# Step 0 of a routed feed-forward tower: spreading the first pair's gates with TensorE instead of through device memory

**Profiler page.** The page is one execution under the profiler, slowest core; times in us unless marked ns, Lnnn a source line. Parts: engine busy times, 40 slices in busy tenths (PEclk is TensorE's granted clock), DMA queues, the critical chain, the costliest instruction groups (busy, mean ns, idle before and its releaser), DMA issues.

```text
span 248.1 us, 5974 instructions
## 1 busy us (share of the span) xinstructions
PE 211.6 (85%) x2394; PEld 88.3 (36%) x2398; DVE 159.6 (64%) x331; ACT 106.6 (43%) x188; POOL 77.8 (31%) x122
## 2 busy tenths in 40 slices
PE   0477876699899989998986889999999999998892
PEld 0354533034433433334542424434342523232210
DVE  3424673236795794798379498879889785928161
ACT  1228631123353353351245346555655555454530
POOL 4000465243352263303554307170625323201010
PEclk9999999569979988999999999999999999999997
DMA  7632399999698689710010669677663919384751
GB/s 144 147 121 53 81 223 239 262 264 260 178 260 209 174 225 262 194 68 18 3 42 4 168 154 213 137 161 162 164 156 103 210 53 242 77 215 104 180 132 42
DMA packets 26282, 37.85 MB, mean 153 GB/s; under 512 B 15888, under 2 KB 17104, under 8 KB 26256
## 3 DMA queue, kind: packets, MB, share of 16 engines
q1 hardware_dynamic: 19376, 19.92, 33.6%
q0 software_dynamic: 5216, 16.98, 26.4%
q10 hardware_dynamic: 1664, 0.58, 1.2%
HBM read 17.79 MB, written 2.83 MB: 83 GB/s over the span
## 4 chain that ended last, share of the span: by engine, by line
PE 60%; DVE 13%; DMA 9%; issue 9%; ACT 5%; POOL 2%; POOLq 1%; SPq 0%; DVEq 0%; ACTq 0%
PE PS L662 11%; PE PS L686 10%; PE PS L826 8%; PE PS L815 7%; PE PS L800 7%; DMA G<-Gs 5%; PE PS L746 3%; DVE Htab L954 2%; PE PS L698 2%; PE PS L837 2%; DMA WB<-gate_scratch 2%; ACT OT L566 2%; DMA cst<-consts 2%; PE PS L610 1%; PE PS L757 1%
## 5 line engine op out<-in xcount | busy, mean ns | idle before, releaser
L229 POOL DMA_DIRECT2D G<-Gs x64 | 33.6, 530 | 63.1 <-ACT Gs L472 56.8
L662 PE MATMUL PS<-A,BD 32*32 32x256 f32 x1024 | 35.8, 410 | 9.7 <-ACT Gs L472 6.4
L1071 DVE SCALAR_TENSOR_TENSOR H2g<-PS,nb_s,WB 128x1024 f32<-128x1024 f32 x24 | 30.8, 1283 | 13.6 <-PE PS L815 10.9
L488 ACT ACTIVATE H<-PS,b_s 128x512 f32<-128x512 f32 x48 | 30.2, 679 | 11.8 <-PE PS L800 11.8
L998 DVE COPY Gs<-PS 128x512 f32<-128x512 f32 x32 | 20.9, 686 | 21.0 <-PE PS L662 12.0
L686 PE MATMUL PS<-G,cnt 128*64 128x512 f32 x128 | 33.6, 662 | 0.0
L472 ACT ACTIVATE Gs<-PS 128x512 f32<-128x512 f32 x32 | 17.6, 595 | 33.3 <-PE PS L662 29.4
L400 POOL TENSOR_TENSOR GP<-GG,GP 32x512 fp32r<-32x512 f32 x8 | 10.2, 1269 | 66.2 <-ACT GP L504 66.2
L800 PE MATMUL PS<-X,W1s 64*128 64x512 f32 x96 | 27.1, 641 | 1.3 <-ACT H L488 1.3
L815 PE MATMUL PS<-H,W2s 64*64 64x512 f32 x192 | 26.1, 614 | 1.5 <-DVE H2g L1071 1.5
L826 PE MATMUL PS<-H2g,W3s 128*64 128x512 f32 x96 | 25.7, 616 | 0.9 <-DVE Y L1132 0.5
(11 more groups left out here) (114 smaller groups left out, 289.1 us busy)
## 6 DMA issues: line engine op xcount, KB each, us to landing
G<-Gs POOLq DMA_DIRECT2D x64, 256.0 KB, 6.5
WB<-gate_scratch SPq DMA_DIRECT2D x48, 256.0 KB, 5.3
xb<-ids_scratch SPq DMA_DIRECT2D x8, 256.0 KB, 3.8
h_out<-Y SPq DMA_DIRECT2D x8, 256.0 KB, 2.7
GG<-gate_scratch SPq DMA_DIRECT2D x64, 12.0 KB
vo_scratch<-VOs SPq DMA_DIRECT2D x2, 256.0 KB, 2.1
VOr<-vo_scratch SPq DMA_DIRECT2D x4, 128.0 KB, 3.1
wk_s<-wk SPq DMA_DIRECT2D x2, 128.0 KB, 5.0
```

The costliest lines, as they stand in the source:

```text
L229: eng.dma_start(G2[half % G2_RING][first::8, :, :], Gs[n % GS_RING][:, m, :]).then_inc(sent[n % GS_RING][m], 16)
L488: ins = act.activation(H1[q][:, u * HT:(u + 1) * HT], PS[:, B_L1 + u, :], ACT.Relu, bias=b1_s[:, u, q:q + 1])
L662: ins = pe.matmul(PS[32 * x:32 * x + 32, B_G + i, w * NV:(w + 1) * NV], BD[n % BD_RING][rows, x].rearrange("p c f -> p (c f)")[:, w::2], A ...
L1071: dve.scalar_tensor_tensor(out=H2g[q][:], in0=two_banks(l2_bank(q)), scalar=nb2_s[:, q:q + 1], in1=WB[s % RING][:, q, :], op0=ALU.max, op1 ...
```

**Starting point.**

| | us |
|---|---|
| median of three runs | 247.37 (247.05 to 250.84) |
| the profiled execution | 249.88 |
| span of the profile in it | 248.1 |
| TensorE busy | 211.6 (85%) |
| VectorE busy | 159.6 (64%) |
| ScalarE busy | 106.6 (43%) |
| GpSimd busy | 77.8 (31%) |

**Task.**

```python
rh = jax.nn.relu(features @ router_w1 + router_b1)
expert_logits = jax.nn.softmax(rh @ router_w2 + router_b2, axis=-1)
top_w, top_i = jax.lax.top_k(expert_logits, TOP_K)
routing_weights = jax.nn.softmax(top_w, axis=-1)
h1 = jax.nn.relu(jnp.einsum('bsd,edh->bseh', features, expert_w1) + expert_b1)
h2 = jax.nn.relu(jnp.einsum('bseh,ehf->bsef', h1, expert_w2) + expert_b2)
expert_out = jnp.einsum('bsef,efo->bseo', h2, expert_w3) + expert_b3
sel = jnp.take_along_axis(expert_out, top_i[:, :, :, None], axis=2)
combined = jnp.sum(sel * routing_weights[..., None], axis=2)
```

**Change tried.** For step 0 and pair 0 only, the gates are spread over the partitions on TensorE: a matmul whose weights are one gate column repeated 64 times and whose moving operand is the identity puts, for 128 tokens, each token's gate into all 64 partitions. Sixteen such matmuls (two banks of 512 tokens, four groups of 128 tokens, two experts) fill B_Y and B_H; ScalarE copies both banks into WB[0][:, 0], and VectorE takes the product in two halves of 512 tokens (`gate2_first`). The two WB loads of pair 0 in step 0 are no longer issued. GT and the other loads stay.

Around it the order of pass 0 and 1 changes. On TensorE the three calls of layer 1 of step 0 and `layer2(0, 0)` move into pass 0, in the place of seven `keep_warm` matmuls (three and four); `hidden(1)` comes after the spread. On ScalarE the relu calls of step 0 move with them, and an Exp on a constant is issued before `rows_out(0)`. On VectorE `centre(2)` comes before the first product, `one_hot_ids(3)` after it, and `variance(2)` moves into pass 1, behind `rank_experts(1)`.

```diff
+        def wb_count(s, q):
+
+            return 32 * (s // RING + 1 - (s % RING == 0 and q == 0))
...
-                    for q in range(PAIRS):
+                    for q in range(i == 0, PAIRS):
                         for e in range(2):
...
             take_h(1)
+            act.wait_ge(const_ready, 1)
+            act.activation(rt[:, 5, :], mhalf[:], ACT.Exp)
             rows_out(0)
             squares(1)
             hidden_out(0)
+            relu1(0, 0)
...
-                if a and not b:
-                    gates_out(i)
+                if i == 0:
+                    gates_out(0)
+                    for u in range(2):
+                        act.wait_ge(over_ps, u + 1)
+                        act.activation(WB[0][:, 0, u * HT:(u + 1) * HT], PS[:, (B_Y, B_H)[u], :], ACT.Copy)\
+                           .then_inc(over_sb, 1)
+                    hidden_out(1)
...
+            def gates_over(u):
+
+                if u == 1:
+                    pe.wait_ge(gt_sb, 1)
+                for j in range(4):
+                    for e in range(2):
+                        ins = pe.matmul(PS[e * D:(e + 1) * D, (B_Y, B_H)[u], j * P:(j + 1) * P],
+                                        gate[:, 4 * u + j, e:e + 1].broadcast_to([P, D]), ident,
+                                        start=True, stop=True, skip_group_check=True)
+                ins.then_inc(over_ps, 1)
...
-            keep_warm(3)
+            layer1(0, 0)
...
+                if i == 0:
+                    layer1(0, 1)
+                    layer2(0, 0)
+                    turn_rows(1)
+                    turn_gates(0)
+                    gates_over(0)
+                    gates_over(1)
+                    hidden(1)
+                    layer1(0, 2)
+                    continue
...
+            def gate2_first():
+
+                dve.wait_ge(l2_ps, 1)
+                for u in range(2):
+                    dve.wait_ge(over_sb, u + 1)
+                    ins = dve.scalar_tensor_tensor(out=H2g[0][:, u * HT:(u + 1) * HT], in0=PS[:, B_L2 + u, :],
+                                                   scalar=nb2_s[:, 0:1], in1=WB[0][:, 0, u * HT:(u + 1) * HT],
+                                                   op0=ALU.max, op1=ALU.mult)
+                ins.then_inc(h2_sb, 1)
...
-                if b:
+                if s == 0:
+                    variance(2)
+                if s > 0:
                     gate2(s, 0)
...
+                if i == 0:
+                    centre(2)
+                    gate2_first()
+                    one_hot_ids(3)
+                    continue
```

More of the change, by code:

```diff
@@ L202, in build @@
         gg_ld = [sem(f"gg_ld{i}") for i in range(RING)]
+        over_ps, over_sb = sem("over_ps"), sem("over_sb")
         gg_zero, gp_hi, gp_ready = sem("gg_zero"), sem("gp_hi"), sem("gp_ready")
@@ L321, in _ @@
                         for q in range(PAIRS):
-                            sp.wait_ge(wb_ld[i % RING][q], 32 * (i // RING))
+                            if wb_count(i - RING, q):
+                                sp.wait_ge(wb_ld[i % RING][q], wb_count(i - RING, q))
                         sp.wait_ge(gg_ld[i % RING], 128 * (i // RING))
@@ L537, in _ @@
             hidden_out(0)
+            relu1(0, 0)
             for i in range(STEPS + LAG):
                 a, b, s, ahead = i < STEPS, i >= LAG, i - LAG, i + 1 < STEPS
+                if s == 0:
+                    relu1(0, 2)
                 if a:
@@ L546, in _ @@
                     take_h(i + 2)
+                if i == 0:
+                    relu1(0, 1)
                 if a:
@@ L555, in _ @@
                     gates_hi(s)
-                if 0 <= s + 1 < STEPS:
+                if 1 <= s + 1 < STEPS:
                     relu1(s + 1, 0)
@@ L566, in _ @@
                     act.activation(OT[:], PS[:, B_Y, :], ACT.Copy).then_inc(ot_sb, 1)
-                if ahead:
+                if b and ahead:
                     hidden_out(i + 1)
@@ L740, in gather @@
                     pe.wait_ge(gt_sb, i - 2)
+                if i == 3:
+                    pe.wait_ge(over_sb, 2)
                 high = upper(Htab[:])[:, :, i * TB:(i + 1) * TB].rearrange("p k b f -> p k (b f)")
@@ L858, in _ @@
                     gather(i + 2)
-                if b:
-                    layer1(s, 2)
[L861 to L868, removed]
+                if i == 0:
[8 more added lines that the diff above has]
+                    continue
+                if s > 0:
+                    layer1(s, 2)
+                layer2(s, 1)
+                layer3(s, 0)
+                if a:
+                    turn_gates(i)
+                layer2(s, 2)
+                if s + 1 < STEPS:
                     layer1(s + 1, 0)
-                if b:
-                    layer3(s, 1)
+                layer3(s, 1)
                 if ahead:
                     turn_rows(i + 1)
[L874 to L877, removed]
+                layer3(s, 2)
                 if ahead:
                     hidden(i + 1)
-                if b:
-                    turn_out(s)
+                turn_out(s)
         @block.vector
@@ L1067, in gate2 @@
                 dve.wait_ge(l2_ps, PAIRS * s + q + 1)
-                dve.wait_ge(wb_ld[s % RING][q], 32 * (s // RING + 1))
+                dve.wait_ge(wb_ld[s % RING][q], wb_count(s, q))
                 if s >= 1 and q == 0:
@@ L1157, in _ @@
                     gates(i)
[L1158 to L1162, removed]
+                if i == 0:
+                    centre(2)
+                    gate2_first()
+                    one_hot_ids(3)
+                    continue
+                gate2(s, 1)
+                if ahead:
+                    normalise(i + 1)
+                gate2(s, 2)
                 if i + 2 < STEPS:
```

**Forecast.** It took TensorE as the bound, full after 157 us, with slack where step 0 changes into step 1. turn_gates(1) at 144.1 instead of 145.65 gave 1.5 us off the 247.37 us median: 245.9 us, range 244.5 to 248.4.

**Outcome.** The kernel now needs 1.1% less time.

The changed kernel takes 244.5 us (median of 4 runs, 243.99 to 245.85), the kernel before 247.49 us beside it (4 runs, 247.05 to 250.84). The ratio is 0.9885 with a 95% interval of 0.985 to 0.992: 2.0 to 3.7 us faster, which is less than 2%. A second comparison of 6 and 11 runs gave 0.9839 (0.9757 to 0.9921). The ratios leave out, on both sides, executions more than 1.5% above the fastest of the same kernel; the medians count them all. The forecast of 245.9 us is 1.4 us too slow. The profiled execution of the changed kernel took 244.02 us, its span 242.2.

A forecast was written before the change was run, and what follows sets the result against it.

The forecast's parts named there:

- The place and the chain: Step 0 into step 1: spread, hidden(1), layer1(0,2), router(1), ranking and gates(1) lead to turn_gates(1), TensorE waiting 1.1 us there.
- the sum: Times added from turn_gates(0) through spread, router(1), ranking and gates(1): turn_gates(1) at 144.1 against 145.65, gain 1.5 us.
- spread, one bank: On TensorE after turn_gates(0), eight float32 matmuls per 512 tokens: 1.2 us a bank, 2.4 us for both.
- The rule on weight loads: Skill's rule for TensorE: weight loads overlap running matmuls only where row groups differ, making a bank a sum, not a maximum.
- rival 2: Spread on TensorE: weights and columns one after the other, 2.2 us a bank, 247.9 us, no difference; chance 0.15.
- Loads: Step 0's queue: two fewer WB issues bring GG 1.24 us sooner, GP ready at 148.3, 0.7 us to spare.
- Rival 3: At L830: GG lands no sooner than before, TensorE waits 0.5 us for GP; gain 1.0, 246.4 us; chance 0.07.
- First layers moved ahead: TensorE, in place of keep_warm fillers: step 0's layer1(0,0), layer1(0,1) and layer2(0,0) fit idle time and cost nothing.
- Exp table: ScalarE: the 1.28 us table load moves into 3.75 us idle before X, costs nothing; unmoved, the first Exp is pushed back.
- Rival 1: Whole TensorE gap goes: bank 1.0 us, ranking chain closer, 2.7 us gained, 244.7 us; chance 0.15.
- the 4.72 us: TensorE's useless time around step 0 into step 1, gaps 1.02, 0.30, 1.12, 1.47 plus 0.81 us fillers: the change's limit.
- Rival 4: Between turn_gates(0) and hidden(1): spread runs record by record, 3.5 us a bank, 3.1 us slower, 250.5 us; chance 0.10.

The follow-up runs named there:

- before again: The kernel before, unchanged, profiled a second time: stage time 33.55 us, whole 249.55 us.
- router early: Changed kernel with hidden(1) ahead of the spread's second bank and router(1) before layer1(0,2), run twice: stage 31.80 and 31.03 us, whole 244.35 and 247.62 us.
- order alone, fillers in the gap: Changed kernel without the spread, all six WB loads issued, 16 fillers in TensorE's wait for the first gate product: stage 33.40 us, whole 251.1 us.

**Why the prediction was right, and where not.**

*The place and the chain: right.* The forecast put the bound of the changed stage at spread, hidden(1), router(1), ranking, gates(1), turn_gates(1), with TensorE waiting for VectorE there. The trace shows the spread at its head, the ranking and the gates at its end, a gap of 0.79 us (forecast 1.1), and the doubled spread moves the stage by all it adds. Between spread and ranking the profile's chain goes the other way, over the second bank's copy, the half product and the one-hots; the forecast had that way free at 139.3, 0.1 us ahead of the router's. Both ways came out at 138.87, so the router alone was not the bound. With 3.59 us (134.47 - 130.88) added to the changed kernel's times, the steps of the sum stand so:

| step | forecast | measured | lag to forecast |
|---|---|---|---|
| spread, one bank | 1.2 | 0.96 | |
| first product done | 138.4 | 138.08 | -0.3 |
| router(1) starts | 138.75 | 138.21 | -0.54 |
| ranking of step 1 | 139.4 | 138.87 | -0.53 |
| gates(1) ready | 143.96 | 143.27 | -0.69 |
| turn_gates(1) | 144.1 | 143.33 | -0.77 |

*The term that was mis-sized: the spread.* "I take 1.2 us per bank, near the loads' row" is the largest error, 0.48 us of the 0.77. The other bound, the contraction's columns, 0.94 us, was the price: 0.96. The weight loads, 1.25 us by the router's row, add nothing that can be seen: the router's 0.155 us a record is not what a weight load costs when 128 columns of other matmuls run beside it. The rest are small: hidden(1) 0.57 us for 0.64, 0.16 us in VectorE's work from ranking to gates (4.40 for 4.56), and the release of turn_gates(1), 0.06 for 0.16.

*The rule on weight loads.* Here each matmul uses all 128 rows, and 16 loads with 16 x 128 columns took 0.96 us, where loads and columns in turn would be 2.2. So the serial reading (rival 2) is refuted by the row. The Trainium skill (TensorE: Matmul & The Clock Gate, section on packing small matmuls) also lets a load go ahead when it goes to a background weight buffer, which the prediction left out; 0.96 us agrees with that, and not with the rule that only differing row groups overlap.

*Loads: right in outcome, wrong in size.* GG was to come 1.24 us sooner, the pace of the issues; it came 2.1 us sooner, since the loads land some 1.1 us apart and not 0.62. GP was to have 0.7 us to spare and had 0.77. The forecast looked at GG alone; with the two loads kept VectorE also waited for the WB loads of pairs 1 and 2. Rival 3 (a transfer takes the wait over) was a real danger, at 0.5 us too cheap: TensorE wants GP 0.8 us sooner than forecast, so its own condition, GG no sooner than before, costs 1.3 us (the estimate above), and with the two loads kept it was 2.35, the whole gain, in the one execution. It didn't come because the loads were left out.

*First layers moved ahead: half right.* They cost nothing, as said: on the common clock the transposes start at 133.71, as before. The sum counts on the room they make (TensorE at turn_gates(1) by 143.0), but does not say what the gain would be without it, and reads as if the spread alone brought it. The spread in the old order gives 0.54 us: without the moved layers TensorE has no room left.

*Exp table.* The move costs nothing, as said. Without it the table load comes behind relu1(0,0), and that has no effect on the stage time (31.20).

*Rivals 1 and 4.* Rival 1 named the right price (1.0 us a bank, "the ranking chain runs closer") and 2.7 us; the stage gained 2.26. Its limit did not hold as worked out: TensorE still waits 0.86 and 0.79 us, and the 4.72 us leave out the 0.82 us of fillers and the 0.58 us of waiting ahead of router(0), where layer1(0,0) went. So "all that this change can take" was too low. Rival 4 (record by record) fell with the 0.96 us.

*The whole time.* 2.26 us off 247.37 would be 245.1; the median after is 244.5, which is the lower end of the stated range. The difference of 0.6 us lies within the scatter of the rest of the program (97.4 to 99.0 us behind the stage, 6.8 us ahead of it), so that the median came out there and not higher or lower is chance; the 2.26 us of the stage are what the forecast's 1.5 is to be held against.

**What to carry to other kernels.**

A detour through memory is worth removing only together with what stands in its shadow: the work that the bound engine must do meanwhile has to be moved ahead, and the transfers that were queued behind must still arrive in time. Here the order alone gave nothing, the shorter queue alone nothing, the spread with the shorter queue 0.5 of 2.3 us, and the spread with the new order but two loads ahead in the queue nothing in its one run. Price a new form of matmul by the row with the same contraction and output shape first, and only then by its weight loads. Where two kernels differ in one stage, compare that stage between two fixed instructions, since the rest of the program may differ by more than the edit.

**What the runs showed of the hardware.**

- Behind a gap of 4.66 us on TensorE the granted clock was 0.50, and the next two calls took 1.98 and 1.57 us, not 1.09 and 1.08; with fillers in that gap it was 1.00. A long gap is not the only place of it: in "before again" the clock was 0.57 from 136 to 140 us, behind a gap of 1.12 us that the first run of the same kernel had too, at 1.00. There layer1(0,1) and layer2(0,0) took 1.95 and 1.91 us, and the stage was only 0.11 us longer, since VectorE's product waits 2.64 us for its load there anyway. The changed kernel has no gap above 0.86 us in this place and held 1.00, so the lost fillers cost it nothing.
- A broadcast load of 256 KB lands some 1.1 us after the one ahead of it in the queue, though SyncE issues one every 0.62 us. Two such loads ahead put GG off by 2.1 us (before against after) and by 2.9 (the two loads kept), and issuing the two took 1.15 us.
- The last of the four WB loads landed 5.1 us after its issue in the changed kernel, 5.00 in one run of "router early", and 6.72 in the other run of that same program.
- Sixteen float32 records of 128 columns, each with its own weights of 128 rows and 64 columns, took 0.96 us; as many columns in four records of 512 took 0.94.
- The first part's length differs from execution to execution by up to 6.8 us (110.96 to 117.74), and TensorE's clock in it differs too. In the stretch of 70 to 80 us it was 0.83 in the kernel before (first part to 117.05) and 1.00 in the changed one (to 113.46). Both runs of "router early" (117.74 and 117.26), whose first part is the changed kernel's, show 0.83 as well, and a run of the kernel before took 244.99 us, so both lengths come with and without the change. The clock in that stretch doesn't tell the length by itself: "order alone, fillers in the gap" has 1.00 there and 116.88. What sets it was not looked into.
